# A new order of all engines in the linear-attention step, the decays' row sums as one product of 24 rows

### What does this kernel compute?

```python
conv = sum((xp[:, k:k + Ss, :] * conv_w[:, k] for k in range(KCONV)))
mixed = jax.nn.silu(conv)                     # q, k, v
A = -(jnp.einsum('bhnid,bhnjd->bhnij', k_beta, kc) * decay) * strict
Tm = jax.scipy.linalg.solve_triangular(eye - A, ..., lower=True, unit_diagonal=True)
...
def step(St, inp):
    attn = jnp.einsum('bhid,bhjd->bhij', q_i, k_i) * dec_i
    v_new = u_i - jnp.einsum('bhid,bhdv->bhiv', kcd_i, St)
    inter = jnp.einsum('bhid,bhdv->bhiv', q_i * jnp.exp(g_i)[..., None], St)
    out_i = inter + jnp.einsum('bhij,bhjv->bhiv', attn, v_new)
    St_new = St * jnp.exp(g_last)[..., None, None] + jnp.einsum(
        'bhid,bhiv->bhdv', k_i * jnp.exp(g_last[..., None] - g_i)[..., None], v_new)
...
normed = core * jax.lax.rsqrt(var + EPS) * norm_w * jax.nn.silu(zr)
return jnp.einsum('bsv,hv->bsh', normed.reshape(Bs, Ss, VAL_DIM), W_out)
```

### What does the change do?

- The order of the calls within the step, and in the lists behind the last step, is another on each engine. silu of unit i moves from the next step to the end of its own. On GpSimd the first inversion piece of a group comes ahead of `powers`, in the steps that have one.
- The row sums of the decays were four products of 6 rows and 128 columns. Now the 24 rows of the four blocks lie under one another, with zeros outside each block, and one product of 512 columns adds them. The rows are loaded by four DMAs instead of one.
- `square` waits for the whole of silu, not for its first half. The waits on the convolution follow its new order.
- The output weights of units 12, 13 and 10 are issued in step 16, ahead of the last systems' store and load, instead of behind them.

```diff
-        unit_rows = low_sign[0:2 * SUM_PARTS, :].rearrange("p (b s q i) -> p b s q i", b=2, s=2, q=4)
+        unit_rows = low_sign[0:8 * SUM_PARTS, 0:2 * 5 * P].rearrange("p (b q i) -> p b q i", b=2, q=5)
...
+            CONV_ORDER = [(1, 0), (1, 1), (2, 1), (3, 1), (2, 0), (3, 0)]
+            def conv_done(u, shift, pair):
+                return 12 * u + 2 * CONV_ORDER.index((shift, pair)) + 2
...
-                    pe.wait_ge(s_rows[u % 2], 16 * (u // 2 + 1))
+                    pe.wait_ge(s_rows[u % 2], 64 * (u // 2 + 1))
...
-                    for q in range(4):
-                        mm = pe.matmul(bank[2][:, q * P:(q + 1) * P], unit_rows[:, u % 2, 1, q, :],
-                                       unit_rows[:, u % 2, 0, q, :], start=False, stop=q == 3)
-                    mm.then_inc(s["d"], 1)
+                    pe.matmul(bank[2][:, :], unit_rows[:, u % 2, 4, :], unit_rows[:, u % 2, 0:4, :],
+                              start=False, stop=True).then_inc(s["d"], 1)
...
-                    pool.wait_ge(s["mix"], 2 * u + 1)
+                    pool.wait_ge(s["mix"], 2 * u + 2)
...
-                sp.dma_start(unit_rows[:, u % 2, :, :, :].rearrange("p s q i -> p (s q i)"),
-                             sum_rows[u].rearrange("r s q i -> r (s q i)")).then_inc(s_rows[u % 2], 16)
+                sp.wait_ge(s["rows_set"], 2)
+                for q in range(4):
+                    own = slice(2 * SUM_PARTS * q, 2 * SUM_PARTS * (q + 1))
+                    sp.dma_start(unit_rows[own, u % 2, q:5:4 - q, :],
+                                 sum_rows[u, :, :, q, :]).then_inc(s_rows[u % 2], 16)
...
+                    if i == NK:
+                        for u in (12, 13, 10):
+                            load("w_out", u)
...
+            pool.memset(unit_rows, 0.0).then_inc(s["rows_set"], 1)
```

More of the change, by code:

```diff
@@ L1466, in tensor_unit @@
                     f0.proj(pe, 0)
+                if b7:
+                    b7.read_state(pe)
                 if m6:
@@ L1472, in tensor_unit @@
                     b7.solve_own(pe)
+                if b8:
+                    b8.turn_out(pe)
                 if m6:
                     m6.merge_w(pe, 5)
-                if b8:
-                    b8.turn_out(pe)
                 if f0:
                     f0.zproj(pe)
-                if b7:
-                    b7.attend(pe)
+                if f1:
+                    f1.squares(pe)
                 if m6:
@@ L1483, in tensor_unit @@
                 if f1:
-                    f1.squares(pe)
                     f1.kturn(pe)
+                if b7:
+                    b7.attend(pe)
+                if f1:
+                    f1.decays(pe)
+                if m6:
+                    m6.merge_w(pe, 6)
                 if b8:
                     b8.out_proj(pe)
[L1488 to L1491, removed]
+                if b6:
+                    b6.solve_other(pe)
                 if m5:
@@ L1517, in scalar_unit @@
                     f0.taps(act, 1)
-                if b7:
-                    b7.scale_v(act)
+                if b8:
+                    b8.keep_onT(act)
                 if m6:
@@ L1533, in scalar_unit @@
                     f1.decay(act)
-                    f1.vtoken(act)
+                if b7:
+                    b7.out_squares(act)
                 if b6:
                     b6.scale_vs(act)
-                    b6.keep_state(act)
                 if f0:
                     f0.tanh(act)
+                if b6:
+                    b6.keep_state(act)
                 if m5:
                     m5.keep_inv(act, 4)
+                if f1:
+                    f1.vtoken(act)
             def vector_unit(dve, i):
@@ L1552, in vector_unit @@
                     f2.systems(dve)
-                if f1:
-                    f1.silu(dve)
+                if b8:
+                    b8.normal(dve)
                 if b7:
@@ L1561, in vector_unit @@
                     f0.conv(dve, 1, 0)
-                if b8:
-                    b8.normal(dve)
-                if f0:
                     f0.conv(dve, 1, 1)
-                    f0.conv(dve, 2, 0)
+                    f0.conv(dve, 2, 1)
                     f0.gatez(dve)
+                if m6:
+                    m6.mask_z(dve, 6)
                 if b7:
                     b7.out1(dve)
-                if m6:
-                    m6.mask_z(dve, 6)
                 if f0:
-                    f0.conv(dve, 2, 1)
+                    f0.conv(dve, 3, 1)
                 if f1:
                     f1.clamp(dve)
-                    f1.small(dve)
+                if f0:
+                    f0.conv(dve, 2, 0)
+                    f0.conv(dve, 3, 0)
+                if m5:
+                    m5.mask_z(dve, 4)
                 if b7:
                     b7.variance(dve)
+                if f1:
+                    f1.small(dve)
                 if f0:
[L1580 to L1583, removed]
+                    f0.silu(dve)
             def gpsimd_unit(pool, i):
@@ L1593, in gpsimd_unit @@
                     d4.invert(pool, 2)
+                if d3:
+                    d3.invert(pool, 0)
+                if d4:
                     d4.invert(pool, 3)
@@ L1596, in gpsimd_unit @@
                     f1.powers(pool)
+                    f1.own_decay(pool)
                 if b7:
                     b7.root(pool)
[L1599 to L1603, removed]
                 if d4:
                     d4.spread(pool)
+                if d3:
+                    d3.invert(pool, 1)
             def transfers(sp, load):
@@ L1631, in transfers @@
                 last.load(sp)
-                for u in (10, 12, 13):
-                    load("w_out", u)
                 last.store(sp)
@@ L1637, in transfers @@
                     load("w_out", u)
-            front = {NK - 1: Front(NK - 1)}
-            middle = {u: Middle(u) for u in range(NK - 5, NK)}
-            back = {u: Back(u) for u in range(NK - 7, NK)}
+            front = {u: Front(u) for u in range(NK - 2, NK)}
+            middle = {u: Middle(u) for u in range(NK - 6, NK)}
+            back = {u: Back(u) for u in range(NK - 8, NK)}
             def tensor_last(pe):
+                back[10].read_state(pe)
                 middle[11].merge_z(pe, 5)
@@ L1646, in tensor_last @@
                 middle[11].merge_w(pe, 5)
+                back[9].turn_out(pe)
+                back[10].solve_own(pe)
                 middle[13].merge_w(pe, 4)
                 middle[11].merge_z(pe, 6)
-                back[10].solve_own(pe)
+                back[10].attend(pe)
                 middle[11].merge_w(pe, 6)
+                middle[12].merge_z(pe, 4)
                 middle[13].merge_z(pe, 5)
-                back[10].attend(pe)
-                middle[12].merge_z(pe, 4)
+                middle[12].merge_w(pe, 4)
@@ L1665, in tensor_last @@
                 back[13].solve_other(pe)
                 middle[12].merge_w(pe, 5)
+                back[13].new_state(pe)
+                back[11].solve_own(pe)
+                middle[12].merge_z(pe, 6)
                 back[11].attend(pe)
-                back[10].turn_out(pe)
-                back[13].new_state(pe)
-                middle[12].merge_z(pe, 6)
                 back[13].read_state(pe)
                 middle[12].merge_w(pe, 6)
+                back[10].turn_out(pe)
+                back[13].solve_own(pe)
@@ L1673, in tensor_last @@
+                back[12].solve_other(pe)
                 back[10].out_proj(pe)
-                back[12].solve_other(pe)
-                back[13].solve_own(pe)
+                back[11].turn_out(pe)
+                back[13].attend(pe)
+                back[12].new_state(pe)
+                back[11].out_proj(pe)
+                back[12].read_state(pe)
                 middle[14].merge_z(pe, 4)
-                back[12].new_state(pe)
                 middle[15].merge_z(pe, 4)
                 middle[14].merge_w(pe, 4)
+                back[12].solve_own(pe)
@@ L1715, in scalar_last @@
                 middle[11].keep_inv(act, 5)
+                back[10].scale_v(act)
                 middle[13].keep_inv(act, 4)
[L1717 removed]
+                back[10].out_squares(act)
                 middle[11].keep_inv(act, 6)
[L1719 removed]
+                back[9].keep_onT(act)
+                middle[13].keep_inv(act, 5)
                 back[11].scale_vs(act)
[L1721 removed]
+                middle[12].keep_inv(act, 4)
                 back[11].keep_state(act)
[L1723 to L1724 removed]
                 middle[13].keep_inv(act, 6)
[L1726 removed]
                 back[13].scale_vs(act)
                 middle[12].keep_inv(act, 5)
[L1729 removed]
+                back[11].scale_v(act)
                 back[13].keep_state(act)
                 back[11].out_squares(act)
+                back[10].keep_onT(act)
                 middle[12].keep_inv(act, 6)
@@ L1734, in scalar_last @@
                 back[13].scale_v(act)
```

(39 more changed lines are left out.)

42 lines of the change are left out of this document (13 added, 29 removed).

### What did one profiled run look like?

One profiled execution on the slowest core, in us unless ns is written; L12 is line 12 of the kernel. 1 busy time (PEld: TensorE's weight loads), 2 busy tenths in 40 slices (PEclk: granted clock), 3 DMA queues, 4 the chain that ended last, 5 costly groups with the idle time before them and its releaser, 6 DMA issues.

```text
span 462.0 us, 10805 instructions; the slowest of 8 cores (456.1 to 462.0 us)
## 1 busy us (share of the span) xinstructions
PE 358.5 (78%) x4126; PEld 282.6 (61%) x4126; DVE 304.3 (66%) x822; ACT 220.8 (48%) x577; POOL 167.0 (36%) x365
## 2 busy tenths in 40 slices
PE   0185898754847375887699999999999997798954
PEld 0164675543635254676478778777787775686743
DVE  1787899985873436886665778777887775233532
ACT  1521544653223253542355656657666665455633
POOL 3201303301031511338382562744727547261120
PEclk9997755598887768988777899999999999779996
DMA  7886000000000003332523335144351211402000
GB/s 198 245 187 204 0 1 1 1 1 0 1 0 1 1 13 103 133 99 92 122 93 54 96 82 134 52 112 131 98 133 50 48 50 40 111 14 60 1 23 13
DMA packets 47555, 32.32 MB, mean 70 GB/s; under 512 B 28176, under 2 KB 39952, under 8 KB 47504
## 3 DMA queue, kind: packets, MB, share of 16 engines
q1 hardware_dynamic: 46736, 29.07, 23.2%
q0 software_dynamic: 624, 2.23, 1.8%
q10 hardware_dynamic: 144, 0.33, 0.3%
HBM read 26.06 MB, written 5.57 MB: 68 GB/s over the span
## 4 chain that ended last, share of the span: by engine, by line
POOL 21%; issue 17%; PE 12%; DMA 11%; DVE 9%; ACT 4%; POOLq 0%; ACTq 0%; SPq 0%; DVEq 0%
POOL tern L1123 6%; POOL arena L1120 6%; DMA inverses<-tern 4%; DMA arena<-inverses 4%; PE bank L862 3%; POOL hid L1037 2%; DVE cod L979 2%; DMA systems<-arena 2%; PE bank L537 2%; DMA tern<-systems 2%; PE bank L550 2%; POOL arena L1154 1%; DVE hh L601 1%; POOL softmax_space L1443 1%; POOL tern L1114 1%
## 5 line engine op out<-in xcount | busy, mean ns | idle before, releaser
L979 DVE SCALAR_TENSOR_TENSOR cod<-bank,taps,cod 128x128 f32<-128x128 f32 x192 | 74.1, 441 | 18.9 <-ACT cod L935 18.3
L862 PE MATMUL bank<-xnT,w_mix 128*128 128x256 f32 (+1 forms) x256 | 60.3, 388 | 3.5 <-DVE cod L979 3.5
L862 PEld LDWEIGHTS bank<-xnT,w_mix 128*128 128x128 f32 x256 | 48.1, 215 | 10.3 <-issue 4.2
L935 ACT ACTIVATE cod<-bank,taps 128x128 f32<-128x128 f32 (+1 forms) x64 | 24.9, 444 | 36.2 <-PE bank L862 28.0
L1123 POOL TENSOR_TENSOR tern<-tern,arena 64x14 f32<-64x14 f32 (+6 forms) x112 | 31.4, 280 | 8.8
L1120 POOL TENSOR_TENSOR arena<-tern 64x14 f32<-64x14 f32 (+6 forms) x112 | 30.2, 270 | 8.2
L1025 DVE SCALAR_TENSOR_TENSOR arena<-bank,softmax_space,act_s 128x128 f32<-128x128 f32 x64 | 18.0, 344 | 19.2 <-PE bank L926 19.2
L378 POOL TENSOR_SCALAR rstd<-mv 128x1 f32<-128x1 f32 x11 | 2.4, 218 | 73.9 <-DVE mv L354 73.9
L1042 POOL TENSOR_TENSOR softmax_space<-softmax_space,power 128x2 f32<-128x2 f32 x16 | 11.2, 701 | 46.5 <-DVE softmax_space L996 46.5
L1277 DVE COPY arena<-bank 32x128 f32<-32x128 f32 (+1 forms) x48 | 16.1, 336 | 15.9 <-PE bank L1213 14.5
L1252 ACT ACTIVATE arena<-bank 32x256 f32<-32x256 f32 x64 | 23.8, 373 | 4.3 <-PE bank L1230 3.2
(11 more groups left out here) (247 smaller groups left out, 1002.5 us busy)
## 6 DMA issues: line engine op xcount, KB each, us to landing
w_mix<-in_w_mix SPq DMA_DIRECT2D x16, 512.0 KB, 4.0
w_z<-in_w_z SPq DMA_DIRECT2D x16, 256.0 KB, 2.9
systems<-arena SPq DMA_DIRECT2D x16, 256.0 KB, 3.2
w_out<-in_w_out SPq DMA_DIRECT2D x14, 256.0 KB, 3.9
arena<-in_w_up SPq DMA_DIRECT2D x1, 1024.0 KB, 9.8
arena<-in_w_gate SPq DMA_DIRECT2D x1, 1024.0 KB, 12.5
arena<-in_w_down SPq DMA_DIRECT2D x1, 1024.0 KB, 17.7
arena<-in_up POOLq DMA_DIRECT2D x1, 1024.0 KB, 16.0
```

The lines of the kernel that those rows point to most:

```text
L862: mm = pe.matmul(bank[pair][:, j * T + first:(j + 1) * T], w_mix[u % 2][:, k, c * P:(c + 1) * P], xnT[:, k, first:T], start=(k == 0), stop ...
L935: act.activation(cv[:, dst], bank[c // 2][:, src], ACT.Copy, scale=taps[:, u, c, TAPS - 1:TAPS]).then_inc(s["tap"], 1)
L979: dve.scalar_tensor_tensor(cv[:, dst], bank[c // 2][:, src], taps[:, u, c, TAPS - 1 - shift:TAPS - shift], cv[:, dst], ALU.mult, ALU.add). ...
```

### How long did it take before?

| | before |
|---|---|
| time, median of 3 runs | 471.86 us (470.52 to 472.31) |
| the profiled execution's own time | 463.78 us |
| its span, slowest core (core 0) | 462.0 us |
| spans of the 8 cores | 456.1 to 462.0 us |
| busy: TensorE, VectorE, ScalarE, GpSimd | 358.5, 304.3, 220.8, 167.0 us |
| linear attention in the span | about 160 to 446 us |
| mean granted TensorE clock | 0.862 |

### What was predicted before the run?

TensorE was taken to bound the full steps. From 471.9 us, 6.3 us in about 9 full steps and about 1 us after step 16 came off (7.3 us), giving 464.5 us, range 457 to 471.5.

### Did it help?

Slower: a run takes 1.3% more time than it did.

| | before | after |
|---|---|---|
| time, median of 20 runs each | 469.48 us | 471.36 us |
| ratio of the runs, 95% interval | | 1.0134 (1.0093 to 1.0174) |
| the profiled execution's own time | 463.78 us | 472.81 us |
| its span, slowest core | 462.0 us (core 0) | 471.0 us (core 7) |
| spans of the 8 cores | 456.1 to 462.0 us | 460.0 to 471.0 us |

The change makes the kernel 1.3% slower. The medians lie closer than the ratio, because the ratio leaves disturbed runs out and the medians don't.

The account below looks back on a forecast made before the run.

Parts of the forecast that it names:

- TensorE sets the pace of a full step: Periodic step of the linear attention: TensorE counts as busy 13.66 of 14 us; a full step lasts 14.62 us.
- about 2.2 us of short waits: TensorE in a full step: about 12.4 us of issue, estimated from the timeline, the remaining 2.2 us short waits.
- the new order takes 0.7 us of them in each of about nine steps: Full steps: state read behind a projection and other work ahead of the new state save 0.7 us each, 6.3 us together.
- the first steps gain nothing: First attention steps, 9 to 10 us each and filled by VectorE: no gain expected.
- the weights loaded sooner and the new order there give about 1 us: After step 16, chain through the last systems' store and load (4.95 and 4.51 us), inversions and merges: about 1 us gained.
- The way named to the other side: Silu waits for tanh (0.94 us); decI, powers, v tokens come later: 0.4 us more in 15 steps, 478 us; slower 0.12.
- the 0.1 us a step that it was to save: 24-row product in each step: moves 512 columns like the four small ones (0.39 us), saves about 0.1 us a step.
- the later square: Square in the step costs nothing, as it waits for GpSimd anyway.

### Why was the prediction wrong?

The forecast was 464.5 us (464.6 by its own sum), faster by 7.3 us; the change made the kernel slower by 1.3% (1.0093 to 1.0174).

**The main cause** is the order of the lists behind step 16, the last step of the pipeline, together with the three loads of output weights that the change puts ahead of the last systems' store and load. With all of these put back and the rest of the change kept, the kernel took 0.9974 of the time before instead of 1.0134: they cost about 1.6%, 7.5 us. The two ratios come from two chips; on the chip of the 0.9974, the changed kernel with only GpSimd's root of unit 10 moved took 1.0089. In the traces the loss lies in the tail, from the start of step 15 to the last output projection: 88.4 us, before 82.4 us. It has two parts.

- Two waits. In the queue of the DMA issues the load of unit 10's weights waits for its buffer and holds the store of the last-but-one group's inverses, so their spread comes 10.7 us behind their inversion, not 6.1 us. And GpSimd now does the root of unit 10 ahead of the last inversion; it waits 7.44 us for a variance on core 0, while before the inversion waited only for its own DMA, 4.45 us. With idle products (matmuls whose result nobody reads) in TensorE's waits, putting the weight loads back and the root behind the second piece of that inversion took the ratio from 1.0001 to 0.9911: about 4.2 us, at nearly the same time at half clock (8.1 and 7.3 us).
- TensorE's clock. In the tail the clock is at half for 31.1 us in the mean, before for 20.9 us. On one kernel, the one before, a core with 11 us at half clock needs 78.4 us for the tail and one with 27 us needs 85.0 us. Idle products in the waits of the changed kernel, which only add work, cut the half-clock time to 8.1 us and the ratio from 1.0134 to 1.0001. The Trainium skill (TensorE: Matmul & The Clock Gate, "What's actually happening") says the same of the direction: "the default state is throttled, and activity releases the throttle".

The two hide one another. Without the idle products, moving the root gave 0.4%, less than the intervals tell apart, and the weight loads nothing. Both together gave 1.0184: in that profiled execution three cores stayed at half clock for 44 to 51 us, and the slowest core counts. How the 7.5 us divide is not settled. With idle products the old lists take 0.9907 and the new ones 1.0001, so 4.4 us remain, but of these a part can be clock too (0.9 us at half clock with the old lists, 8.1 us with the new ones).

Point by point:

- That TensorE sets the pace of a full step, with about 2.2 us of short waits in it, and that the new order takes 0.7 us of them in each of about nine steps: right in kind, the step fell from 14.62 to 14.06 us, 0.56 us. But there were seven such steps, not nine: 3.9 us, not 6.3.
- That the first steps gain nothing: they lost 1.2 us each, and 0.9 us each on the four cores whose clock was never granted at 0.81 of full. VectorE's idle time in them rose from 2.4 to 3.5 us a step. One part is silu, which now waits up to 0.74 us for tanh in steps where it didn't wait before. Another is that the Gram products stand ahead of the v turns and wait 0.98 us for the exponential of the decays, which the turns used to cover, and the convolution of the second pair then waits for late projections (in one early step of core 1 ScalarE's taps wait 1.10 us for TensorE and VectorE 1.20 us for the taps; before, 0.53 and 0.62 us). Steps 5 to 7 gave back 5.0 of these 6.0 us (14.9 to 13.3 us each), as they seem to have been waiting for the first group's round trip. This reading of the early steps was not tried apart.
- **The step that failed** is "the weights loaded sooner and the new order there give about 1 us" behind step 16. This stretch lost 6.0 us. I had read only the DMA's part of it, the store and load of the last systems, and not asked what the moved load waits for, who stands behind it in the same queue, nor what GpSimd's first entry waits for.
- The sum took the granted clock of the kernel before as given. In the tail it isn't: all eight cores now fall to half clock in step 16, before it were two.
- The sum had no term for the clearing of the 24-row buffer. GpSimd's clearing runs beside VectorE's normalisation ahead of the attention and makes that 0.85 us longer on every core.
- The way named to the other side was silu waiting for tanh, and v tokens later, 0.4 us more in each step. It happened in the first steps, where silu came to wait up to 0.74 us for tanh. In the full steps this wait fell from 0.84 to 0.44 us, and they got shorter.
- The 24-row product takes the same 0.39 us as the four small ones did, as said; the 0.1 us a step that it was to save didn't enter the sum. What it and the later square are worth by themselves was not measured; together with the step's order they are worth 0.3%, not told apart from nothing.

What stays open: why, with the root and the weight loads put back, some cores stay at half clock for 27 to 31 us on end; and why the rest of the new lists, which in the filled kernels costs the mean core about 3 us (3.8 and 6.8 us under the kernel before), doesn't show in the ratios of the slowest core (0.9911 and 0.9907).

### What carries over to other kernels?

A load moved forward in an in-order queue carries its own wait with it, and everything behind it in the queue waits too: look up what frees its buffer, and what is issued next. The same holds for a small operation put ahead of a long chain on an engine that is otherwise idle. Where TensorE has short waits, a sum over durations must not take the granted clock as fixed: compare cores of one execution at different clocks for its price, and fill the waits with idle products to tell a cost in waiting from a cost in clock.

### What did the runs show of the hardware?

- TensorE's clock can fall without a long wait ahead of it. On all eight cores of the kernel with the new step, waits of 0.61 and 0.83 us, 1.3 us apart among small products of step 16, are followed by 7 to 14 us at half clock. The length of one wait doesn't tell it: the kernel before has a wait of 1.02 us at the same place on all eight cores, and the clock fell behind it on two. With 17 products of 128 rows x 256 columns in the waits and the old lists behind step 16, seven of eight cores kept full clock through a tail of 77 to 78 us; with the new lists the same products left 3 to 17 us at half clock.
- Three times a VectorE instruction ended 0.15 us behind the GpSimd clearing that ran beside it. One of 128 x 256 f32, which takes 0.41 us elsewhere in the kernel, took 1.62 us beside a clearing of 1.37 us, 1.33 us beside one of 1.30 us (24 x 1280 bf16, added by the change) and 0.47 us beside one of 0.45 us.
- A third level of the clock showed, 0.81, in code that is the same in both kernels; core 6 of the kernel after:

```profile
core 6: us, PE busy (x) PEld busy (x) DVE busy (x) ACT busy (x) POOL busy (x), PEclk, DMA share, GB/s
92.00:109.00 17.00, 9.36 (x79) 6.62 (x77) 14.24 (x32) 7.76 (x18) 0.00 (x0) 0.81 0.00 0
```

Four cores had it in place of the full clock, from 51 to about 211 us, and no core in the profiled execution of the kernel before. It isn't tied to the change: seven traces of changed kernels from two other chips don't show it, and on a third chip, where the traces of two changed kernels show it on two cores, the kernel before had one or more cores at a mean clock of 0.81 to 0.83 in all its seven runs. The Trainium skill (TensorE: Matmul & The Clock Gate, "Seeing it yourself") tells of a peak-current limiter that takes a whole die to 13/16 of the clock once three cores of it run dense matmuls; 13/16 is the 0.81 here, but two cores of each die had it and the two others were at full clock, and no run here shows what brings it on.
